# Merged routing and expert stage: form of the logits, order inside a step, and the step at which the experts begin

**Profile.** The page is one execution under the profiler, slowest core; times in us unless marked ns, Lnnn a source line. Parts: engine busy times, 40 slices in busy tenths (PEclk is TensorE's granted clock), DMA queues, the critical chain, the costliest instruction groups (busy, mean ns, idle before and its releaser), DMA issues.

```text
span 3232.6 us, 50218 instructions
## 1 busy us (share of the span) xinstructions
PE 2802.8 (87%) x14192; PEld 2089.9 (65%) x14192; DVE 2623.9 (81%) x8220; ACT 1658.2 (51%) x3276; POOL 1817.1 (56%) x1908
## 2 busy tenths in 40 slices
PE   1999878899999999999999999955999999999955
PEld 1666556666666676667666766632677777778844
DVE  2667489999999999999999999967777777875556
ACT  0344355555555555555555555545555555542234
POOL 0000077777677777777777777724666767675410
PEclk9999989999999999999999999976999999999977
DMA  5666399999999999999999999944676777767789
GB/s 162 172 180 176 113 383 403 390 410 409 406 404 405 404 405 402 405 404 402 402 404 407 402 402 405 404 146 158 211 223 218 232 221 229 223 216 223 218 336 385
DMA packets 355853, 1010.22 MB, mean 313 GB/s; under 512 B 57004, under 2 KB 79276, under 8 KB 355468
## 3 DMA queue, kind: packets, MB, share of 16 engines
q0 software_dynamic: 215808, 759.59, 59.6%
q1 hardware_dynamic: 139788, 247.66, 24.9%
HBM read 859.65 MB, written 147.42 MB: 312 GB/s over the span
## 4 chain that ended last, share of the span: by engine, by line
DMA 31%; PE 28%; DVE 18%; issue 7%; ACT 7%; POOL 6%; SPq 2%; POOLq 0%; ACTq 0%; DVEq 0%
DMA patch<-patch_table,index 27%; DVE banks L880 9%; PE banks L1329 8%; PE banks L1341 6%; PE banks L1205 6%; DVE blend L880 5%; POOL patch L526 4%; DMA out_y<-res 3%; ACT banks L626 2%; PE banks L1294 2%; PE banks L1318 2%; ACT zsh L581 1%; POOL results L544 1%; PE banks L1288 1%; POOL patch_table L536 1%
## 5 line engine op out<-in xcount | busy, mean ns | idle before, releaser
L526 POOL DMA_INDIRECT patch<-patch_table,index x1296 | 1224.9, 945 | 881.9 <-DVE bnmv L892 404.8
L1259 PE MATMUL banks<-samp,wdcn 128*128 128x256 f32 x5184 | 1226.8, 380 | 0.0
L880 DVE SCALAR_TENSOR_TENSOR banks<-patch,weight,banks 128x256 f32<-128x256 f32 x2592 | 1116.9, 485 | 82.6 <-ACT banks L626 44.0
L1259 PEld LDWEIGHTS banks<-samp,wdcn 128*128 128x128 f32 x5184 | 935.4, 190 | 100.5
L626 ACT ACTIVATE banks<-patch,weight 128x256 f32<-128x256 f32 x1296 | 618.5, 478 | 680.5 <-DMA patch<-patch_table,index 493.4
L1246 PE MATMUL banks<-ident,blend 128*128 128x128 f32 x2592 | 479.9, 294 | 133.2 <-DVE blend L880 103.4
L880 DVE SCALAR_TENSOR_TENSOR blend<-patch,weight,banks 128x256 f32<-128x256 f32 x1296 | 562.3, 476 | 0.0
L1246 PEld LDWEIGHTS banks<-ident,blend 128*128 128x128 f32 x2592 | 262.4, 141 | 441.5 <-issue 337.4
L544 POOL DMA_INDIRECT results<-yrow,dest_i x320 | 315.6, 986 | 211.9 <-DVE yrow L1118 135.7
L633 ACT ACTIVATE samp<-banks 128x512 f32<-128x512 f32 x648 | 375.2, 579 | 37.6 <-PE banks L1259 37.2
L536 POOL DMA_INDIRECT patch_table<-tok,to_row x288 | 276.4, 960 | 174.3 <-DVE to_row L1053 88.7
(11 more groups left out here) (165 smaller groups left out, 2359.1 us busy)
## 6 DMA issues: line engine op xcount, KB each, us to landing
xrow<-patch_table SPq DMA_DIRECT2D x160, 258.0 KB
ygot<-results SPq DMA_DIRECT2D x72, 512.0 KB, 7.1
w2b<-in_experts SPq DMA_DIRECT2D x80, 384.0 KB, 3.6
patch_table<-xn SPq DMA_DIRECT2D x48, 576.0 KB, 3.4
patch<-patch_table,index POOLq DMA_INDIRECT x1296, 9.0
w1s<-in_experts SPq DMA_DIRECT2D x80, 256.0 KB, 3.3
xin<-in_x SPq DMA_DIRECT2D x48, 384.0 KB, 3.9
xx<-in_x SPq DMA_DIRECT2D x36, 512.0 KB, 6.4
```

What stands on the lines that cost most here:

```text
L526: pool.indirect_dma_start(patch[:, n % SLOTS, :], None, table[0:ENTRIES], bass.IndirectOffsetOnAxis(ap=index[:, tile, k:k + 1], axis=0),). ...
L880: ins = nc.vector.scalar_tensor_tensor(blend[:, t % 2, j] if c == CORNERS - 1 else acc, patch[:, n % SLOTS, c * C:(c + 1) * C], weight[:, ...
L1259: last = nc.tensor.matmul(cv_ps[g % 2][:, m], wdcn[:, h, k, m * P:(m + 1) * P], samp[:, t % 2, h], start=(k == 0 and h == 0 and m == 0), s ...
```

**Timings so far.**

| what | before |
|---|---|
| time, median of 3 runs | 3233.59 us (3233.11 to 3234.31) |
| the profiled execution's own time | 3234.43 us |
| its span | 3232.6 us |
| TensorE matmul busy | 2802.8 us, 87% |
| VectorE busy | 2623.9 us, 81% |
| ScalarE busy | 1658.2 us, 51% |
| GpSimd busy | 1817.1 us, 56% |
| mean granted TensorE clock | 0.967 of full speed |
| first and last copy of a group's tokens for the router (`tokT`), one in each of 36 steps | start at 2142.2 and 2873.6 us |

**Computes.**

```python
x = x + deform_conv_bn_relu(ln_c(x))
t = to_tokens(x)                               # 18432 tokens x 256
n = ln_t(t)
probs = softmax(n @ router_w.T)                # 8 experts
rw, re = top_k(probs, 2); rw = rw / rw.sum(-1)
out = n
for e in range(8):
    y = gelu(n @ w1[e] + b1[e]) @ w2[e] + b2[e]
    out = out + combine[:, e:e+1] * y          # weight rw where e was chosen
x = from_tokens(t + out)
```

**Change tried.** The logits were made with the experts on the partitions (router weights stationary, 512 tokens moving), copied by ScalarE and transposed on TensorE. Now each 128 tokens are the stationary operand and the router's eight columns move, so that the logits come with tokens on the partitions. The places of several parts in a step change on TensorE, VectorE and ScalarE, the experts begin in step 8 and not 9 (`FIRST`), the stage has 48 steps and not 49, and a block is closed as soon as it is full, with the rule for which groups a block's rows wait for changed to suit.

```diff
@@ -76,7 +76,7 @@
 DESTS = 6
 HALF_BLOCKS = 2 * BLOCKS
 MOVING = BLOCKS - EXPERTS
-FIRST = 9
+FIRST = 8
 STEPS = FIRST + BLOCKS // 2
 SPREAD = 10
 FETCHES = 4
...
@@ -442,7 +438,7 @@
 
                 def load_rows(m):
                     k, u = m // 2, m % 2
-                    groups = min(MGROUPS, (k + 8) // 2 + 1)
+                    groups = min(MGROUPS, (k + 9) // 2)
                     if u == 0:
                         sp.wait_ge(listed, groups if k < MOVING else MGROUPS + 1)
                         for q in range(TOKBUF):
@@ -672,14 +668,8 @@
                 def tokens_out(g):
                     act.wait_ge(tok_transposed, g + 1)
                     if g > 0:
-                        act.wait_ge(routed, g)
+                        act.wait_ge(logits_done, g)
                     nc.scalar.activation(tokT[:], t2_ps, ACT.Copy).then_inc(tokT_ready, 1)
-
-                def logits_out(g):
-                    act.wait_ge(routed, g + 1)
-                    if g > 0:
-                        act.wait_ge(logits_done, g)
-                    nc.scalar.activation(lgT[:], lgT_ps, ACT.Copy).then_inc(lgT_ready, 1)
 
                 def exps(g):
                     act.wait_ge(ldif_done, g + 1)
@@ -710,20 +700,18 @@
                 for s in range(STEPS):
                     for q in range(4):
                         n = 4 * (s - FIRST) + q
-                        if 0 <= n + 1 < HALF_BLOCKS:
-                            gelu(n + 1)
-                        if q == 0 and 1 <= s <= MGROUPS:
-                            tokens_out(s - 1)
-                        if q == 1 and 1 <= s <= MGROUPS:
-                            logits_out(s - 1)
-                        if q == 1 and s + 1 < MGROUPS:
-                            relu(s + 1)
                         if q == 2 and 1 <= s <= MGROUPS:
                             exps(s - 1)
                         if q == 2 and s < MGROUPS:
                             token_deviation(s)
                         if q == 3 and s < MGROUPS:
                             tokens(s)
+                        if 0 <= n + 1 < HALF_BLOCKS:
+                            gelu(n + 1)
+                        if q == 0 and 1 <= s <= MGROUPS:
+                            tokens_out(s - 1)
+                        if q == 1 and s + 1 < MGROUPS:
+                            relu(s + 1)
 
 
                 def scale_seconds(g):
@@ -929,6 +917,8 @@
                 link3(nc.vector.tensor_scalar(limit[:], rowat[:], float(BLOCK), None, ALU.add))
                 nc.vector.memset(starts[:], 0.0)
                 nc.vector.memset(filled[:], 0.0)
+                for s in range(2):
+                    dve.wait_ge(conv_out[s], 16 * (SENT // 2))
                 link3(nc.vector.tensor_copy(finished[:, 1], iota[:, 0]))
 
                 def add_x(g):
@@ -1008,7 +998,7 @@
                 def open_blocks(g):
                     dve.wait_ge(ranks_read, g + 1)
                     nc.vector.tensor_tensor(over[:], place[:], limit[:].unsqueeze(1).to_broadcast(wide), ALU.is_ge)
-                    nc.vector.tensor_tensor(crossed[:], ends[:], limit[:], ALU.is_gt).then_inc(dve_slots, 1)
+                    nc.vector.tensor_tensor(crossed[:], ends[:], limit[:], ALU.is_ge).then_inc(dve_slots, 1)
                     nc.vector.tensor_scalar(finished[:, 0], limit[:], -float(BLOCK), None, ALU.add)
                     dve.wait_ge(dve_slots, g * SLOT_STEPS + 1)
                     nc.vector.tensor_tensor(newsum[:], sums[:], crossed[:].unsqueeze(1).to_broadcast([P, EXPERTS + 1, EXPERTS]),
@@ -1023,7 +1013,7 @@
                     nc.vector.tensor_tensor(jump[:], newat[:, 0:EXPERTS], limit[:], ALU.subtract).then_inc(dve_slots, 1)
 
                 def done_blocks(g):
-                    first = max(0, 2 * g - EXPERTS)
+                    first = max(0, 2 * g + 1 - EXPERTS)
                     return first, min(2 * g + 2, MOVING) - first
 
                 def place_tokens(g):
@@ -1124,12 +1114,12 @@
                         placing = 2 <= s < MGROUPS + 2
                         gating = 1 <= s <= MGROUPS
                         entering = s < MGROUPS
-                        if q == 0 and placing:
-                            read_ranks(s - 2)
                         if q == 0 and gating:
                             residual(s - 1)
                         if q == 0 and entering:
                             add_x(s)
+                        if q == 0 and placing:
+                            read_ranks(s - 2)
                         if q == 1 and placing:
                             open_blocks(s - 2)
                         if q == 2 and gating:
@@ -1149,9 +1139,9 @@
                             choose_experts(s - 1)
                         if 0 <= n < HALF_BLOCKS:
                             add_bias(n)
-                        if q == 1 and placing:
+                        if q == 2 and placing:
                             list_blocks(s - 2)
-                        if q == 1 and s == MGROUPS + 1:
+                        if q == 2 and s == MGROUPS + 1:
                             list_open_blocks()
 
 
@@ -1290,14 +1280,9 @@
 
                 def route(g):
                     pe.wait_ge(tokT_ready, g + 1)
-                    for h in range(HALVES):
-                        last = nc.tensor.matmul(lgT_ps, rws[:, h], tokT[:, h], start=(h == 0), stop=(h == HALVES - 1))
-                    last.then_inc(routed, 1)
-
-                def logits_to_tokens(g):
-                    pe.wait_ge(lgT_ready, g + 1)
                     for t in range(MT):
-                        last = nc.tensor.transpose(lg_ps[:, t], lgT[:, t * P:(t + 1) * P], ident[0:EXPERTS, 0:EXPERTS])
+                        for h in range(HALVES):
+                            last = nc.tensor.matmul(lg_ps[:, t], tokT[:, h, t * P:(t + 1) * P], rws[:, h], start=(h == 0), stop=(h == HALVES - 1))
                     last.then_inc(logits_done, 1)
 
                 def rank(g):
@@ -1345,22 +1330,20 @@
                 for s in range(STEPS):
                     for q in range(4):
                         n = 4 * (s - FIRST) + q
-                        if q == 2 and 1 <= s <= MGROUPS:
-                            logits_to_tokens(s - 1)
                         if 0 <= n + 1 < HALF_BLOCKS:
                             first_layer(n + 1)
-                        if q == 0 and 1 <= s <= MGROUPS:
-                            tokens_to_channels(s - 1)
+                        if q == 0 and 2 <= s <= MGROUPS + 1:
+                            rank(s - 2)
+                        if q == 1 and s < MGROUPS:
+                            x1_to_tokens(s)
                         if q == 1 and 1 <= s <= MGROUPS:
                             route(s - 1)
-                        if q == 1 and s < MGROUPS:
-                            x1_to_tokens(s)
                         if 0 <= n + 2 < HALF_BLOCKS:
                             transpose_rows(n + 2)
                         if 0 <= n < HALF_BLOCKS:
                             second_layer(n)
-                        if q == 3 and 1 <= s <= MGROUPS:
-                            rank(s - 1)
+                        if q == 0 and 1 <= s <= MGROUPS:
+                            tokens_to_channels(s - 1)
 
 
                 def sums_to_channels(g):
```

More of the change, by code:

```diff
@@ L206, in build_metaformer @@
         tokT = sb("tokT", [P, HALVES, MG], F32, sm)
-        lgT = sb("lgT", [EXPERTS, MG], F32, sm)
         xrow = sb("xrow", [P, ROWBUF, HJ, ROW], F32, sm)
@@ L271, in build_metaformer @@
         t2_ps = banks[:, 6:8, :]
-        lgT_ps = banks[0:EXPERTS, 6, :]
         lg_ps = banks[:, 7, 0:MT * EXPERTS].rearrange("p (t e) -> p t e", e=EXPERTS)
@@ L331, in build_metaformer @@
         tokT_ready = sem("tokT_ready")
-        routed = sem("routed")
-        lgT_ready = sem("lgT_ready")
         logits_done = sem("logits_done")
```

**Forecast.** The prediction took TensorE to bound the merged steps, busy 91.8 of 100 us. Its terms, 10.8 + 6 - 2, made about 15 us faster: 3218.6 us, between 3196 and 3238 us.

**Outcome.** Faster: a run takes 1.8% less time than it did.

| | before | after |
|---|---|---|
| time, median | 3233.95 us (3233.11 to 3235.5) | 3175.48 us (3172.51 to 3179.03) |
| ratio, 95% interval | 1 | 0.9819 (0.9802 to 0.9836) |
| the profiled execution's own time, its span | 3234.43, 3232.6 us | 3179.03, 3177.2 us |
| TensorE matmul busy | 2802.8 us | 2776.4 us |
| VectorE busy | 2623.9 us | 2616.1 us |

The account below looks back on a forecast made before the run.

Parts of the forecast that it names:

- One step fewer: Experts starting one step earlier: one routing step and one expert step become a merged one, giving 10.8 us back.
- Merged steps shorter by 0.2 us each: In merged steps, less TensorE idle, partly given back at the tokens' transposes: net 0.2 us over 30 steps, 6 us.
- the right two waits of TensorE: In merged steps, idle ahead of the fourth first layer and at the rank matmuls: up to 1.8 us could go.
- the new logits: In merged steps on TensorE, 16 short passes with full weights: estimated 2.2 us, at most 3.5 us, a draw.
- The price that the forecast feared: At the tokens' transposes, waiting for ranks read behind two wide 1.2 us passes: about 1 us comes back.
- The rival with the logits at 3.5 us: Merged steps: passes cost 1.35 us more each step, idle stays 1.8 us; 3263 us; chance of slower 0.16.
- Routing-only steps as long as before: Routing-only steps keep their length within half a microsecond each, perhaps 2 us lost in all.
- ScalarE has room: On ScalarE, the copy of the logits goes, but the engine has room; no size given.
- The forecast's fear of the late read of the ranks: DVE reads ranks behind two wide 1.2 us passes, delaying the tokens' transposes: about 1 us comes back each merged step.
- The late fetch of an odd block's rows: An odd block's rows, fetched only one quarter step behind its last scatter, could add to the loss; no size given.

**Why the prediction was wrong.**

The forecast was 3218 us, about 15 us faster, within 3196 to 3238 us; the kernel took 3175.48 us against 3233.95 us, 58.5 us faster. The direction was right, the size was a quarter of what came. The main cause of the gain is that the steps which do routing and experts together became shorter, by 1.38 us each or 37.4 us in 27 of them, and most of that comes from the place of the rank matmuls. The forecast had three terms.

**One step fewer, 10.8 us.** One routing-only step and one step with experts alone turn into one merged step. This term held, 2 us too large: with the experts put back to step 9 in the changed kernel it took 3184.09 us, 8.6 us more. That kernel has as many steps of each kind as the kernel before, and against it the routing-only steps are 13.7 us shorter together, the merged ones 37.4 us and the experts alone 1.1 us.

**Merged steps shorter by 0.2 us each, 6 us in all.** This is the step that failed most. The merged step went from 22.27 to 20.90 us. The forecast saw the right two waits of TensorE, 1.83 us a step together, and named both moves that act on them, but it let nearly all of that gain be given back: its sum leaves about 1.6 us of idle a step, and 1.03 us is what came. And it charged the new logits 2.2 us, 0.05 us more than the old form, where they took 1.69 us, 0.46 us less. The rest of the 1.4 us, 0.1 to 0.2, is spread over TensorE's other pieces and was in no term. The runs price the moves:

- Before, the rank matmuls stood at the end of a step and waited 0.87 us for the choice of experts by DVE (VectorE). Now they stand one quarter of a step later, behind a layer of 1.73 us, and wait no more: DVE ends the choice at 2618.63, TensorE comes to it at 2618.91. With the rank matmuls alone put back the changed kernel took 3202.66 us, 27.2 us more, and its merged step 21.71 us, 0.81 us longer. This is the largest single part. From the other side, the kernel before with the ranks, the tokens' transposes and DVE's read of the ranks moved, and nothing else, had a merged step of 21.51 us, 0.83 us shorter.
- The listing of blocks stood on DVE ahead of the copy that the first layer of the last quarter waits for. With the listing alone put back the changed kernel took 3187.61 us, 12.1 us more. The wait ahead of that layer grew from 0.53 to 1.65 us, and the merged step to 21.43 us, 0.53 us longer.
- The price that the forecast feared, about 1 us at the tokens' transposes since the ranks are read behind two passes of 1.22 us, is real but half as large: 0.49 us after, and 0.07 us where only the ranks, these transposes and the read were moved. From the choice on DVE needs 3.2 us for an expert's sum, the two passes and the read (2618.63 to 2621.85). TensorE comes to the ranks 0.28 us after the choice and then has them, the rows' transposes and a layer to do (0.50 and 1.88 us for the last two), up to 2621.46; that covers all but the 0.49 us.
- The rival with the logits at 3.5 us was far off in the merged steps: it took the pace of passes with 256 columns for passes with 8. The form of the logits is worth little there, though: with the old form put back the step is 21.06 us, 0.16 us longer, since the longer work fills the wait of 0.53 us ahead of the last quarter's first layer, which goes. With the new form alone on the kernel before, the saved time turned into a longer wait at that layer (27.2 us in 18 steps, not 17.2).

Taken back one at a time, the ranks cost 0.81 us a step, the listing 0.53 us and the logits 0.16 us, 1.50 us together against the measured 1.38 to 1.44 us. That is a rough account and not an exact one, since with the ranks or the listing put back the wait (1.6 and 1.65 us) is longer than it was before (0.87 and 0.96 us): the parts act on each other.

**Routing-only steps as long as before, 2 us lost.** Wrong in sign. They went from 16.25 to 14.76 us, over 7 of them 10 us. In a stretch of them (2150 to 2200 us) the mean granted clock was 0.60, and they are bound by a chain through TensorE, ScalarE (ACT) and DVE. Before, in one of them (start, length, what, of the chain of waits):

```profile
2189.89 3.60 PE banks L1294 x4
...
2193.51 0.59 ACT lgT L682
2194.09 1.41 ACT base L668 x2
...
2195.52 1.28 ACT L686
```

The logits' matmuls take 3.60 us, then ScalarE copies them, then comes its ReLU of the next group and a table load, all in one line with the logits. After, at the same place:

```profile
2186.71 1.57 PE banks L1268 x8
2188.28 1.70 PE banks L1285 x16
...
2190.00 0.20 DVE lmax L953
```

The logits take 1.70 us and DVE has them at once. The forecast wrote that ScalarE has room, which is true by its share of busy time and false on this chain. With the old form of the logits put back into the changed kernel it took 3194.4 us, 18.9 us more, 17 of them before the first expert result. The form by itself did not do it: with the form alone changed, on the kernel before, this stretch was only 6.1 us shorter (the kernel took 3220.77 us, 13.3 us less), and its 16 passes took 3.58 us at a granted clock of 0.50, not 1.70 us at 1.00.

The forecast's fear of the late read of the ranks does apply with the old form: the kernel before with the ranks, the tokens' transposes and the read moved took 3225.38 us, only 9.7 us under 3235.07, because this stretch became 11.3 us longer while 27 merged steps won 20 us. With the new form and all the moves it is 26.7 us shorter than before, 16.3 us of that for one step fewer at the old length. So the parts are worth more together than one by one.

The four undoings add up to 66.8 us (27.2, 18.9, 12.1 and 8.6), more than the 58.5 us there are, so they overlap. The late fetch of an odd block's rows, named as a further danger, came to nothing: TensorE's matmuls waited 1.0 us in all for these rows in the whole stage. The new places of x's transposes ahead of the logits on TensorE and of ScalarE's parts, and the new rule for closing a block, were not tried by themselves.

**What to carry to other kernels.**

A wait at the end of a software-pipelined step can go by moving the waiting work behind the next large piece: 0.87 us of a 22.3 us step here, for a new wait of up to 0.49 us elsewhere. Before charging a late operand against the gain, add up what passes on the waiting engine meanwhile; here 2.8 us of it covered most of a 3.2 us delay. Price each kind of step by its own chain, since the same move shortened the merged steps by 0.83 us and lengthened the routing-only ones by 1.6 us (17.2 us, not 15.64, by the chain). And work taken off one engine is a gain only where that engine sets the pace: 0.53 us less on TensorE ahead of a copy by DVE came back as 0.56 us of wait.

**What the runs showed of the hardware.**

An f32 pass with full 128 x 128 weights and 8 moving columns goes at 106 ns at full granted clock (16 in 1.69 us), half of the 216 ns of a pass with 256 columns over the same size of weights (8 in 1.73 us). The Trainium skill, "TensorE: Matmul & The Clock Gate", section LDWEIGHTS, puts a weight load at the number of columns divided by 1.2, in ns, so 107 ns for 128. By that rule the narrow passes run at the pace of their weight loads, and the trace agrees with it at granted clock 1.00. At 0.50 the same 16 passes took 3.58 us with the form alone changed, 224 ns each and twice the rule; there the measurement decides.

At which clock the logits run differs from step to step. In the changed kernel, in one routing-only step, the windows are the tokens' transposes, x's transposes, and the logits:

```profile
2184.77:2186.71 1.94, 1.94 (x9) 1.94 (x10) 1.77 (x14) 0.00 (x0) 0.00 (x0) 0.50 0.35 74
2186.71:2188.28 1.57, 1.57 (x11) 1.57 (x10) 0.95 (x8) 1.54 (x2) 0.24 (x1) 0.59 0.98 360
2188.28:2189.98 1.70, 1.69 (x16) 1.59 (x15) 0.00 (x0) 1.68 (x3) 1.40 (x2) 1.00 0.76 287
```

With the form of the logits alone changed, on the kernel before, the windows are the tokens' transposes, the wait for ScalarE's copy, and the logits:

```profile
2182.87:2184.82 1.95, 1.94 (x8) 1.54 (x8) 1.95 (x3) 0.00 (x0) 0.83 (x1) 0.50 0.37 136
2184.82:2185.92 1.10, 0.00 (x0) 0.00 (x0) 1.03 (x7) 1.07 (x2) 0.00 (x0) 0.50 0.00 0
2185.92:2189.50 3.58, 3.58 (x17) 3.58 (x18) 3.06 (x21) 2.64 (x3) 0.96 (x1) 0.50 0.81 283
```

In the first the transposes of x fill the time in which ScalarE copies the tokens, TensorE is busy without a gap, and the granted clock goes from 0.50 (1.2 GHz) to 1.00 (2.4 GHz) by the time the logits come: 1.70 us. In the second TensorE stands idle for 1.10 us between the transposes and the logits, the clock stays at 0.50, and the same 16 passes take 3.58 us, as in all eight routing-only steps of that kernel.

The gap does not settle it, though. The changed kernel has seven routing-only steps with x's transposes right ahead of the logits, and in the first and the last of them the logits ran at 0.50 (in the first TensorE was idle for 0.49 us ahead of x's transposes, in the last it was not idle from the tokens' transposes on):

```profile
2145.21:2148.44 3.23, 3.21 (x16) 3.11 (x15) 0.00 (x0) 1.28 (x1) 0.00 (x0) 0.50 0.81 295
...
2230.12:2233.35 3.23, 3.23 (x18) 3.23 (x17) 0.00 (x0) 2.04 (x3) 2.54 (x3) 0.50 0.86 213
```

And where the ranks, the tokens' transposes and the read were moved on the kernel before, the same gap of 1.10 us stands ahead of the logits (in their old form), and yet the clock rose while they ran, to a mean of 0.57 over 3.30 us. So the new order of the parts went with the higher clock in five steps of seven; what sets the moment of the rise stays open, as no run varied the gap alone.
